# Reordering the SBUF tiles of a split-fp32 graph kernel so that the layer operands share the aggregation operands' address offset

## Chip, cores and metric

One core of one Trainium2 chip. The metric is the device time of one execution in microseconds, as the median of several runs; the kernel before takes 407.08 us (three runs, 406.98 to 407.24).

## What is computed

Two graph branches share one 4096 x 4096 adjacency matrix. The first works on `h = relu(layernorm(x))`, the second on a given `x2`; both are 4096 x 128.

```python
def conv(x, a, eps, W, b):
    ax = a @ x
    h = ax + (1.0 + eps[0]) * ax
    for i in range(3):
        h = relu(h @ W[i].T + b[i])
    return h
h = maximum(layernorm(x), 0.0)
out1, out2 = conv(h, adj, eps1, W1, b1), conv(x2, adj, eps2, W2, b2)
return x + concatenate((out1, out2), axis=1) @ Wm.T + bm
```

All is float32.

## The kernel before

The 4096 output rows are cut into 8 groups of 512. For each group the kernel walks the 4096 inner nodes in 8 adjacency tiles of 128 partitions x 2048 (four blocks of 128 nodes x 512 rows, 1 MB), which SyncE's queue loads into a ring of four slots (`adj_raw`). Full precision is kept by a split: ScalarE copies each tile to `adj_hi` in the fp32r type (L237, L247), VectorE subtracts to get `adj_lo` (L403, L430), and the features are split in the same way once, into `feat_hi` and `feat_lo` (X2 and H halves), which stay in SBUF.

TensorE then adds, for each block and branch, three products into one PSUM bank: hi x hi, lo-feature x hi-tile, hi-feature x lo-tile (`add_blocks`, L579 to L589, the matmul at L586). The features are the stationary operand (128 x 128), the adjacency block is the moving one (128 x 512). One tile is thus 24 matmuls, 12 for X2 and 12 for H. Group 0 and group 1 are interleaved at the start (`ORDER`), with group 0 in `layer_ps` banks, which is why some L586 matmuls bear that name.

The three layers and the merge of a group are laid between the tiles of the next group. When an aggregate or a layer is ready, ScalarE takes it out of PSUM into `act_full` (L283, L288), VectorE splits it into `act_hi` (L410) and `act_lo` (L412), and TensorE multiplies with the split weights `w_hi` and `w_lo` (`product`, L674 to L677, the matmul at L676): three matmuls for each branch, so a **layer group** is six matmuls back to back after the 24 of a tile, and a merge is also six, all into one bank. There are 7 groups x (3 layers + 1 merge) = 28 such groups of six. In the last group of rows the X2 branch runs ahead as three products of three matmuls (L727), between H tiles, and the H branch at the end uses plain fp32 matmuls on halves of 256 columns (`w_raw`, `act_full`, L732, L737, L753). At the very start `first_tile` (L614) works on quarter tiles as they land.

A tile of 24 matmuls waits for its hi and lo splits; a layer product waits for `act_lo_done`. Engines' order of work is written out by hand; the change leaves all of it as it is.

SBUF tiles are allocated one behind the other in the order of the `sb(...)` calls (L61 to L95), each size rounded up to 32 bytes per partition. The first tile, `adj_raw`, begins at byte 0x4080 of each partition. Since the five first big tiles are multiples of 0x800 bytes long, they all begin 0x80 above such a multiple. Then `x2_raw` and `x_raw` follow, then nine small tiles for the statistics (544 bytes in all), and behind these the weights and the activations, which so begin elsewhere:

| tile | address before | address after |
|---|---|---|
| adj_raw, adj_hi, adj_lo | 0x4080, 0xC080, 0x14080 | the same |
| feat_hi, feat_lo | 0x1C080, 0x24080 | 0x20080, 0x28080 |
| x2_raw, x_raw | 0x2C080, 0x2E080 | 0x33080, 0x35080 |
| w_raw, w_hi, w_lo | 0x302A0, 0x312A0, 0x322A0 | 0x30080, 0x31080, 0x32080 |
| warm | 0x332A0 | 0x37080 |
| act_hi, act_lo, act_full | 0x33720, 0x34720, 0x35720 | 0x1C080, 0x1D080, 0x1E080 |
| x_res, y_sb | 0x36720, 0x36F20 | 0x1F080, 0x1F880 |
| statistics, bias and other small tiles | 0x30080 to 0x3029F, 0x336A0 to 0x3371F | 0x37480 to the end |

A block of moving operand is 0x800 bytes, a block of stationary operand 0x200 bytes, so within each tile the offset repeats. Before the change every layer operand lies 0x20 above a multiple of 0x80 (weights 0xA0 above one of 0x200, activations 0x720 above one of 0x800), and every aggregation operand 0x80 above one of 0x200 or 0x800.

Of the kernel before, what the change touches and what calls it, by code (L numbers as in the profile page):

```python
# [17 lines left out]
F32R = mybir.dt.float32r  # L18
# [3 lines left out]
P = 128  # L22
ROWS = 512
# [3 lines left out]
LAYERS = 3  # L27
# [5 lines left out]
def gnn_kernel(nc, adj_tiles, adj_first, adj_next, x, x2, x_t, weights_t, biases, eps, out_t):  # L33
# [4 lines left out]
    MATS = 2 * LAYERS + 2  # L38
# [11 lines left out]
    with ExitStack() as ctx:  # L50
        def sb(name, shape, dt=F32):
            return ctx.enter_context(nc.sbuf_tensor(name, shape, dt))
# [9 lines left out]
        adj_hi = sb("adj_hi", [P, RING, TILE_COLS], F32R)  # L62
        adj_lo = sb("adj_lo", [P, RING, TILE_COLS], F32R)

        feat_hi = sb("feat_hi", [P, 2, KBS * P], F32R)
        feat_lo = sb("feat_lo", [P, 2, KBS * P], F32R)
        x2_raw = sb("x2_raw", [P, STAGE, CHUNK])
        x_raw = sb("x_raw", [P, STAGE, CHUNK])
        stats = sb("stats", [P, BATCH_COLS, 6])
        mean_var = sb("mean_var", [P, BATCH_COLS, 2])  # L70
        variance = sb("variance", [P, BATCH_COLS])
# [4 lines left out]
        rstd = sb("rstd", [P, 2, BATCH_COLS])  # L76
        shift = sb("shift", [P, 2, BATCH_COLS])

        w_raw = sb("w_raw", [P, MATS * P])
        w_hi = sb("w_hi", [P, MATS * P], F32R)  # L80
        w_lo = sb("w_lo", [P, MATS * P], F32R)

        warm = sb("warm", [P, ROWS], mybir.dt.bfloat16)
        act_scratch = sb("act_scratch", [P, 2])

        bias = sb("bias", [P, 2 * LAYERS + 1])
        eps_sb = sb("eps_sb", [P, 2])
        agg_scale = sb("agg_scale", [P, 2])

        act_hi = sb("act_hi", [P, 2, ROWS], F32R)  # L90
        act_lo = sb("act_lo", [P, 2, ROWS], F32R)
        act_full = sb("act_full", [P, 2, ROWS])
        h_full = act_full
        x_res = sb("x_res", [P, ROWS])
        y_sb = sb("y_sb", [P, ROWS])  # L95

        acc = [bank("acc_x2"), bank("acc_h")]
        layer_ps = [[bank(f"layer_ps{i}{b}") for b in (X2, H)] for i in range(2)]
# [693 lines left out]
```

## Time and profile before

| | |
|---|---|
| median of the runs | 407.08 us |
| the profiled execution's own time | 407.35 us |
| its span, first to last instruction | 405.6 us |
| mean granted TensorE clock | 0.999 |
| PE busy | 400.7 us (99%) |
| PEld busy | 326.3 us (80%) |
| DVE busy | 241.2 us (59%) |
| ACT busy | 184.9 us (46%) |
| DMA, mean | 188 GB/s |

PE is TensorE's matmuls, PEld its weight loads, DVE VectorE, ACT ScalarE, SPq and ACTq the queues that issue DMAs. The 1.75 us between span and time lie outside the instructions. Matmuls overlap: one of 512 columns is recorded as 389 ns long or more, while the next one starts some 227 ns after it, so the spacing of the starts is the cost, not the duration. In the chain of waits, read in order of time, a piece's length is the time that it adds to the end.

### The profile page before, as it was taken

How to read it: one execution, taken by the hardware profiler on the slowest of the kernel's cores; microseconds unless marked ns; L12 is line 12 of the kernel's file. 1: busy time of each engine (PE TensorE's matmuls, PEld its weight loads, DVE VectorE, ACT ScalarE, POOL GpSimd, SP SyncE). 2: the span in 40 equal slices, each digit the busy share in tenths (PEclk: the TensorE clock that was granted, in tenths of full speed). 3: DMA queues.
4: the chain of work that ended last, by engine and by line, in shares of the span. 5: the costliest groups of instructions: out<-in, count | busy, mean ns of one | idle time of the engine just before them, and what ended most of it. 6: DMA issues, size and time to landing. Idle time of an engine off the chain costs nothing.

```text
span 405.6 us, 4694 instructions
## 1 busy us (share of the span) xinstructions
PE 400.7 (99%) x1745; PEld 326.3 (80%) x1745; DVE 241.2 (59%) x318; ACT 184.9 (46%) x187; POOL 0.2 (0%) x4
## 2 busy tenths in 40 slices
PE   8999999999999999999999999999999999999997
PEld 3888888888888888888888888888888888888884
DVE  5999865675666526755367535657266562846533
ACT  6879875244355142541623416335163441536212
POOL 0000000000000000000000000000000000000000
PEclk9999999999999999999999999999999999999999
DMA  8997874724652817338172582635625455440100
GB/s 297 418 408 299 294 278 165 305 104 155 230 181 108 287 75 284 130 118 295 61 301 104 172 293 61 250 115 219 235 103 207 162 200 206 120 194 0 53 2 27
DMA packets 15132, 76.19 MB, mean 188 GB/s; under 512 B 1936, under 2 KB 2192, under 8 KB 7312
## 3 DMA queue, kind: packets, MB, share of 16 engines
q1 hardware_dynamic: 12240, 71.18, 47.5%
q10 hardware_dynamic: 2880, 4.86, 3.6%
q8 instruction: 7, 0.11, 0.1%
q14 instruction: 5, 0.04, 0.0%
HBM read 73.93 MB, written 2.10 MB: 187 GB/s over the span
## 4 chain that ended last, share of the span: by engine, by line
PE 97%; DMA 1%; DVE 0%; SPq 0%; ACT 0%; DVEq 0%; issue 0%
PE acc_x L586 38%; PE acc_h L586 38%; PE layer_ps L586 9%; PE layer_ps L676 8%; PE merge_ps L676 2%; PE layer_ps L618 1%; DMA adj_raw<-adj_first 1%; PE layer_ps L732 1%; ACT adj_hi L247 0%; DVE act_full L567 0%; DVE y_sb L572 0%; PE merge_ps L753 0%; PE spare_ps L737 0%; PE merge_ps L737 0%; PE acc_x L732 0%; SPq L188 0%
## 5 line engine op out<-in xcount | busy, mean ns | idle before, releaser
L403 DVE TENSOR_TENSOR adj_lo<-adj_raw,adj_hi 128x2048 fp32r<-128x2048 f32 x48 | 109.4, 2289 | 61.0 <-ACT adj_hi L237 61.0
L237 ACT ACTIVATE adj_hi<-adj_raw 128x2048 fp32r<-128x2048 f32 x48 | 90.4, 1909 | 27.4 <-issue 25.0
L586 PE MATMUL acc_x<-adj_hi,feat_hi 128*128 128x512 f32 x224 | 87.5, 390 | 0.0
L586 PE MATMUL acc_x<-adj_hi,feat_lo 128*128 128x512 f32 x224 | 87.3, 390 | 0.0
L586 PE MATMUL acc_h<-adj_hi,feat_hi 128*128 128x512 f32 x224 | 87.2, 389 | 0.0
L586 PE MATMUL acc_h<-adj_hi,feat_lo 128*128 128x512 f32 x224 | 87.2, 389 | 0.0
L288 ACT ACTIVATE act_full<-layer_ps,bias 128x512 f32<-128x512 f32 x42 | 28.9, 689 | 101.6 <-PE layer_ps L676 101.4
L586 PE MATMUL acc_h<-adj_lo,feat_hi 128*128 128x512 f32 x224 | 60.1, 390 | 0.0
L586 PE MATMUL acc_x<-adj_lo,feat_hi 128*128 128x512 f32 x224 | 60.0, 389 | 0.0
L410 DVE CAST act_hi<-act_full 128x512 fp32r<-128x512 f32 x56 | 23.7, 423 | 54.8 <-ACT act_full L288 54.8
L586 PEld LDWEIGHTS acc_x<-adj_hi,feat_hi 128*128 128x128 f32 x224 | 42.0, 188 | 9.2
L586 PEld LDWEIGHTS acc_x<-adj_hi,feat_lo 128*128 128x128 f32 x224 | 42.1, 188 | 9.1
L586 PEld LDWEIGHTS acc_h<-adj_hi,feat_hi 128*128 128x128 f32 x224 | 42.1, 188 | 8.8
L586 PEld LDWEIGHTS acc_h<-adj_hi,feat_lo 128*128 128x128 f32 x224 | 42.0, 188 | 8.7
L586 PEld LDWEIGHTS acc_x<-adj_lo,feat_hi 128*128 128x128 f32 x224 | 42.0, 188 | 8.7
L586 PEld LDWEIGHTS acc_h<-adj_lo,feat_hi 128*128 128x128 f32 x224 | 42.0, 188 | 8.7
L430 DVE TENSOR_TENSOR adj_lo<-adj_raw,adj_hi 128x2048 fp32r<-128x2048 f32 (+2 forms) x21 | 37.0, 1779 | 9.9 <-ACT adj_hi L247 9.9
L412 DVE TENSOR_TENSOR act_lo<-act_full,act_hi 128x512 fp32r<-128x512 f32 x56 | 38.8, 692 | 1.9
L247 ACT ACTIVATE adj_hi<-adj_raw 128x2048 fp32r<-128x2048 f32 (+2 forms) x21 | 31.3, 1502 | 4.8 <-issue 2.4
L283 ACT ACTIVATE act_full<-acc_x,agg_scale 128x512 f32<-128x512 f32 x6 | 4.1, 690 | 46.7 <-PE acc_x L586 46.7
L586 PE MATMUL layer_ps<-adj_hi,feat_hi 128*128 128x512 f32 x56 | 21.8, 389 | 0.0
L586 PE MATMUL layer_ps<-adj_hi,feat_lo 128*128 128x512 f32 x56 | 21.8, 389 | 0.0
(75 smaller groups left out, 251.1 us busy)
## 6 DMA issues: line engine op xcount, KB each, us to landing
adj_raw<-adj_tiles SPq DMA_DIRECT2D x61, 1024.0 KB, 4.8
x_raw<-x SPq DMA_DIRECT2D x15, 256.0 KB, 7.0
adj_raw<-adj_next SPq DMA_DIRECT2D x4, 512.0 KB, 7.2
x_res<-x_t ACTq DMA_DIRECT2D x8, 256.0 KB, 3.3
y_t<-y_sb ACTq DMA_DIRECT2D x7, 256.0 KB, 2.7
adj_raw<-adj_first SPq DMA_DIRECT2D x4, 256.0 KB, 4.8
w_raw<-weights_t ACTq DMA_DIRECT2D x1, 512.0 KB, 6.2
x_raw<-x ACTq DMA_DIRECT2D x1, 256.0 KB, 3.6
```

Source lines behind the costliest of these rows:

```text
L237: act.activation(adj_hi[:, t % RING, :], adj_raw[:, t % RING, :], ACT.Copy).then_inc(adj_hi_done, 1)
L247: act.activation(adj_hi[:, s % RING, cols], adj_raw[:, s % RING, cols], ACT.Copy).then_inc(adj_hi_done if early is None else early_hi_done, 1)
L283: act.activation(act_full[:, b, :], banks[b][:, :], ACT.Copy, scale=agg_scale[:, b:b + 1]).then_inc(act_full_done, 1)
L288: act.activation(act_full[:, b, :], layer_ps[i % 2][b][:, :], ACT.Relu, bias=layer_bias(i, b)).then_inc(act_full_done, 1)
L403: dve.tensor_tensor(adj_lo[:, t % RING, :], adj_raw[:, t % RING, :], adj_hi[:, t % RING, :], ALU.subtract).then_inc(adj_lo_done, 1)
L410: dve.tensor_copy(act_hi[:, b, :], act_full[:, b, :]).then_inc(act_hi_done, 1)
L412: dve.tensor_tensor(act_lo[:, b, :], act_full[:, b, :], act_hi[:, b, :], ALU.subtract).then_inc(act_lo_done, 1)
L430: dve.tensor_tensor(adj_lo[:, s % RING, cols], adj_raw[:, s % RING, cols], adj_hi[:, s % RING, cols], ALU.subtract).then_inc(adj_lo_done i ...
L586: mm = pe.matmul(banks[b][:, :], feat[:, b, kb * P:(kb + 1) * P], rows, start=(kb == 0 and not lo_tile and feat is feat_hi), stop=(kb == K ...
L618: mm = pe.matmul(first_acc[b][:, :], feat[:, b, kb * P:(kb + 1) * P], adj[:, 0, kb * ROWS:(kb + 1) * ROWS], start=(kb == 0 and feat is fea ...
L676: mm = pe.matmul(out, w, a, start=(n == 0), stop=(n == len(parts) - 1))
L732: pe.matmul(tail_layer_ps[i % 2][half], mat(w_raw, layer_mat(i, H)), act_full[:, H, cols], start=True, stop=True).then_inc(tail_h_layer_do ...
```

## The change

Only the order of the `sb(...)` calls differs. No size, no instruction, no wait and no DMA is added or taken away; the last tile ends at the same byte, 0x37720.

```diff
@@ -62,10 +62,29 @@
         adj_hi = sb("adj_hi", [P, RING, TILE_COLS], F32R)
         adj_lo = sb("adj_lo", [P, RING, TILE_COLS], F32R)
 
+        act_hi = sb("act_hi", [P, 2, ROWS], F32R)
+        act_lo = sb("act_lo", [P, 2, ROWS], F32R)
+        act_full = sb("act_full", [P, 2, ROWS])
+        h_full = act_full
+        x_res = sb("x_res", [P, ROWS])
+        y_sb = sb("y_sb", [P, ROWS])
+
         feat_hi = sb("feat_hi", [P, 2, KBS * P], F32R)
         feat_lo = sb("feat_lo", [P, 2, KBS * P], F32R)
+        w_raw = sb("w_raw", [P, MATS * P])
+        w_hi = sb("w_hi", [P, MATS * P], F32R)
+        w_lo = sb("w_lo", [P, MATS * P], F32R)
+
         x2_raw = sb("x2_raw", [P, STAGE, CHUNK])
         x_raw = sb("x_raw", [P, STAGE, CHUNK])
+
+        warm = sb("warm", [P, ROWS], mybir.dt.bfloat16)
+        act_scratch = sb("act_scratch", [P, 2])
+
+        bias = sb("bias", [P, 2 * LAYERS + 1])
+        eps_sb = sb("eps_sb", [P, 2])
+        agg_scale = sb("agg_scale", [P, 2])
+
         stats = sb("stats", [P, BATCH_COLS, 6])
...
@@ -76,23 +95,6 @@
         shift = sb("shift", [P, 2, BATCH_COLS])
 
-        w_raw = sb("w_raw", [P, MATS * P])
-        w_hi = sb("w_hi", [P, MATS * P], F32R)
-        w_lo = sb("w_lo", [P, MATS * P], F32R)
-
-        warm = sb("warm", [P, ROWS], mybir.dt.bfloat16)
...
-        act_hi = sb("act_hi", [P, 2, ROWS], F32R)
-        act_lo = sb("act_lo", [P, 2, ROWS], F32R)
-        act_full = sb("act_full", [P, 2, ROWS])
-        h_full = act_full
-        x_res = sb("x_res", [P, ROWS])
-        y_sb = sb("y_sb", [P, ROWS])
```

## Rows read from the trace of the kernel before

**Rows 1.** The page: busy time by engine, then the chain by engine

```profile
PE 400.7 (99%) x1745; PEld 326.3 (80%) x1745; DVE 241.2 (59%) x318; ACT 184.9 (46%) x187; POOL 0.2 (0%) x4
...
PE 97%; DMA 1%; DVE 0%; SPq 0%; ACT 0%; DVEq 0%; issue 0%
```

**Rows 2.** Chain in order of time: start us, us, what (x matmuls)

```profile
13.06 2.72 PE acc_x L586 x12
...
40.26 27.20 PE layer_ps L586 x120
...
78.35 1.40 PE layer_ps L676 x6
79.75 2.74 PE acc_x L586 x12
82.48 2.73 PE acc_h L586 x12
85.21 1.40 PE layer_ps L676 x6
...
105.81 2.72 PE acc_x L586 x12
...
387.57 0.70 PE layer_ps L676 x3
388.27 2.76 PE acc_h L586 x12
...
397.20 0.70 PE layer_ps L676 x3
```

**Rows 3.** Timeline of PE, 75 to 81 us: start us, duration us, engine, line, operation

```profile
75.46 0.39 PE L586 MATMUL acc_h<-adj_hi,feat_hi 128*128 128x512 f32 x1
75.68 0.39 PE L586 MATMUL acc_h<-adj_hi,feat_lo 128*128 128x512 f32 x1
...
77.27 1.08 PE L586 MATMUL acc_h<-adj_lo,feat_hi 128*128 128x512 f32 x4
78.18 0.39 PE L676 MATMUL layer_ps<-act_hi,w_hi 128*128 128x512 f32 x1
...
79.58 0.40 PE L586 MATMUL acc_x<-adj_hi,feat_hi 128*128 128x512 f32 x1
...
80.28 0.39 PE L586 MATMUL acc_x<-adj_hi,feat_lo 128*128 128x512 f32 x1
```

**Rows 4.** Timeline of PE in the first tile, same columns

```profile
10.15 1.09 PE L618 MATMUL layer_ps<-adj_lo,feat_hi 128*128 128x512 f32 x4
11.08 0.61 PE L618 MATMUL layer_ps<-adj_hi,feat_hi 128*128 128x512 f32 x2
11.54 0.62 PE L618 MATMUL layer_ps<-adj_lo,feat_hi 128*128 128x512 f32 x2
```

**Rows 5.** Waits: who waited for whom, us in total, times, longest us

```profile
ACT act_full L288 <- PE layer_ps L676: 101.4, 21, 7.3
```

**Rows 6.** Groups by line and form: xcount | busy us, mean ns | idle

```profile
L412 DVE TENSOR_TENSOR act_lo<-act_full,act_hi 128x512 fp32r<-128x512 f32 x56 | 38.8, 692 | 1.9
L430 DVE TENSOR_TENSOR adj_lo<-adj_raw,adj_hi 128x512 fp32r<-128x512 f32 x4 | 2.7, 683 | 0.0
```

**Rows 7.** DMA issues: xcount, KB each, median us to landing

```profile
x_res<-x_t ACTq DMA_DIRECT2D x8, 256.0 KB, 3.3
x_raw<-x ACTq DMA_DIRECT2D x1, 256.0 KB, 3.6
y_t<-y_sb SPq DMA_DIRECT2D x1, 128.0 KB, 2.0
y_t<-y_sb ACTq DMA_DIRECT2D x1, 128.0 KB, 1.8
```

**Rows 8.** Chain in order of time, the tail: start us, us, what

```profile
397.90 0.59 PE layer_ps L732 x2
...
399.05 0.70 PE layer_ps L732 x2
399.75 0.43 PE acc_x L732 x2
400.18 0.43 PE merge_ps L737 x2
```

More of the change, by code:

```diff
@@ L77, in gnn_kernel @@
         shift = sb("shift", [P, 2, BATCH_COLS])
-        w_raw = sb("w_raw", [P, MATS * P])
-        w_hi = sb("w_hi", [P, MATS * P], F32R)
-        w_lo = sb("w_lo", [P, MATS * P], F32R)
-        warm = sb("warm", [P, ROWS], mybir.dt.bfloat16)
[L84 to L88, printed above, removed]
-        act_hi = sb("act_hi", [P, 2, ROWS], F32R)
-        act_lo = sb("act_lo", [P, 2, ROWS], F32R)
-        act_full = sb("act_full", [P, 2, ROWS])
-        h_full = act_full
-        x_res = sb("x_res", [P, ROWS])
-        y_sb = sb("y_sb", [P, ROWS])
         acc = [bank("acc_x2"), bank("acc_h")]
```

## The prediction

> **What bounds the kernel now.** I read the page first. TensorE's matmuls fill 99% of the span and 97% of the chain that ended last, while VectorE is busy 59% and ScalarE 46% [rows 1]. Nothing but TensorE's own pace is left to gain from in the middle of the run. A change that only moves tiles can act in one way: it changes how long one matmul keeps the next one waiting. So the second view is the chain in order of time, where the length of a piece over its number of matmuls is the spacing. A stretch of nothing but aggregation takes 27.20 us for 120 matmuls, and 12 take 2.72 us: 226.67 ns each [rows 2]. A layer group takes 1.40 us for six, which is 233.3 ns each, 6.7 ns more, though the shape and the type are the same [rows 2]. And it isn't only the six: the X2 piece that follows is 2.74 us and the H piece before the next group 2.73 us, where 2.72 is the plain price [rows 2].
>
> The third view shows where these extra nanoseconds stand. The last H matmul ahead of the group has some of them, by the piece of 2.73 us. The six layer matmuls take 78.18 to 79.58, and the next three aggregation matmuls 79.58 to 80.28, 0.70 for three instead of 0.68 [rows 3]. The piece of 2.74 holds no more than that, so from there the plain spacing is back. Some ten matmuls carry the excess, one ahead of the six and three behind, and these four have no layer operand. That speaks for a disturbance of TensorE's operand stream that needs several matmuls to settle, and the start of the run shows the same settling with aggregation operands alone: after real waits, four matmuls take 0.93 us (10.15 to 11.08), the next two 0.46, and only then two take 0.45, which is plain [rows 4].
>
> What causes the disturbance in a layer group? Within the aggregation TensorE changes from the hi to the lo tile, from the X2 to the H half, and from one PSUM bank to another, with waits between, and no piece of 12 gets longer for it [rows 2, 3]. What a layer group has to itself is the place of its operands: 0x20 above a multiple of 0x80, where all aggregation operands lie 0x80 above a multiple of 0x200. The change takes that difference away.
>
> **Sum, part by part.**
>
> 1. *The layer groups.* From 13.06 us, where the first whole tile's chain piece begins, to 397.20 us, where the last product of three begins, there are 384.14 us [rows 2]. They hold 1,512 aggregation matmuls (64 tiles less the first, by 24) and 174 of L676 (28 groups of six and two of three), 1,686 in all. At 226.67 ns these are 382.16 us. The excess is 384.14 - 382.16 = 1.98 us. The check by groups: from 78.35 to 105.81 there are four periods of 30 matmuls, 27.46 us for 120, against 27.20 for the plain 120; with the late start of the first that is 0.27 for four, 0.067 each, and 28 x 0.067 = 1.88. The products of three cost 0.70 - 0.68 and then 2.76 - 2.72 in the piece behind, 0.06 with rounding, twice: 0.12. Together 2.00. If address offset is the whole cause, the change returns 1.98 us. If it isn't, it returns nothing. These are the two ends; I take 1.98, since the aggregation rows are the nearest: same form, same engine, back to back, and after the change the same offsets.
>
> 2. *The last product of three* (397.20) gains up to 0.02 us, but the first H layer behind it also waits for VectorE's first half. I count 0, bounded by 0.02.
>
> 3. *VectorE and ScalarE work on moved tiles.* The subtraction into act_lo takes 692 ns, the one of the same size into adj_lo 683 [rows 6], so 9 ns may fall away. In the middle that's hidden: ScalarE waits 101.4 us for layer products [rows 5], so the splits are ready long before TensorE asks. If that cover were gone, the 9 ns would count once for each of the 56 splits, 0.5 us, and as a gain. In the tail some four elementwise steps lie on the chain: a gain of 4 x 9 = 36 ns at most, 0 at least. I take 0.
>
> 4. *fp32 matmuls of the tail.* They already read misplaced operands (w_raw, act_full), and two of them take 0.43 us, 215 ns each [rows 8], with no tail of slow ones behind. There is nothing to gain: 0. This is also the best evidence against my reading, though the form differs (256 columns, plain fp32, two recorded instructions for each matmul).
>
> 5. *DMAs.* The loads of x_res and the stores of y_sb change their SBUF start from 0x20 to 0x80 above a multiple of 0x100. None but the final two stores is waited for on the chain. Their price is bounded by the two 256 KB loads through ScalarE's queue, 3.3 us at the old kind of place and 3.6 at the new (x_raw, though amid the opening crowd of loads) [rows 7]: up to 0.3 for 256 KB, 0.15 for one of 128. The scatter of the two stores, 2.0 and 1.8, is the bound for a gain, 0.2. I take 0, since the bytes are the same. The other loads keep their offset (adj_raw, x2_raw, x_raw) or have tens of us of slack (weights). No queue is moved past.
>
> 6. *Opening.* The ring, x_raw and x2_raw keep their offsets, `warm` and the statistics tiles move, but the chain there is a load, a split and first_tile's waits: 0.
>
> Sum: 407.35 (the profiled execution's own time) - 1.98 = 405.37, span 403.6. The median of the runs stands 0.27 below that execution, so the forecast is 407.08 - 1.98 = **405.1 us**, 0.49% faster.
>
> A rule of the Trainium skill speaks against this. The page "SBUF — State Buffer" gives, in its section on the two separate sides, 16-byte cachelines as what an access pays for. A start at 0x20 is as good as one at 0x80 by that, since both begin a line and both streams cross the same number of them. By it alone term 1 would be 0 and the time stays 407.1. The trace shows the excess but not its cause, so it doesn't settle the rule. Another page, "DMA: Bandwidth & Descriptors", section "How a descriptor splits into AXI transactions", lets a transfer start at the 256-byte boundary below its address: 1,024 bytes from 0x20 span 33 beats of 32 bytes, from 0x80 36. By it the final stores get a little slower, a few hundredths of a us as an estimate, so term 5 would be a small loss. No row here shows it.
>
> **Rivals.**
>
> *A. No change* (the disturbance comes from something else in a layer group). Two products with a new start, another writer of the operand, weights from another tile: any of these would stay. For it: the tail's fp32 matmuls pay nothing for the same offset, and aggregation matmuls with good offsets are slow too behind a group [rows 3, 8]. Against it: the merge has one product of six where a layer has two of three, and both cost 1.40 and the same slow piece behind. Bank changes and waits in the aggregation cost nothing. Time 407.1, chance 0.13. The cacheline rule above leads here.
>
> *B. Half.* The layer matmuls themselves reach 226.67, but the change of tile still disturbs the stream and its settling stays, or the reverse. Six at plain spacing return 28 x 40 ns = 1.1 us; the settling alone is 28 x 27 ns = 0.8. Time 406.0 to 406.3, chance 0.10.
>
> *C. Slower.* feat_hi and feat_lo move up by 0x4000, and act_hi, act_lo and act_full now lie right behind adj_lo. If what counts is not the offset but which region stationary and moving operand are read from together while ScalarE and VectorE write, the aggregation's 1,512 matmuls, now undisturbed, could get the excess. Place: every L586 matmul. Price: up to 6.7 ns each, 10.1 us. The turning point is 1.98 / 1,512 = 1.3 ns a matmul where the group gain is had, and 0.5 ns where it isn't. A third of the price without the group gain gives 410.4. For it only: nothing in the trace shows the new places. Against it: the four ring slots and the eight blocks in each feature half lie at many distances from one another, and every tile of 12 takes 2.72 [rows 2]. Chance 0.05.
>
> **How the numbers follow.** My case has 0.72, A 0.13, B 0.10, C 0.05. A measurement of this kernel can tell some 0.2%, 0.8 us, from no change, so my case and all but the edge of B count as faster: 0.80. The same within 0.2%: A and that edge, 0.15. Slower: 0.05. The range's low end is 405.1 less 0.04 (elementwise), 0.2 (stores) and the runs' scatter of 0.1, rounded: 404.8. The high end takes B in, 406.3. Left out are A and C, 0.18.
>
> **What would show it.** Right: the chain has 1.36 us for each six L676 matmuls and 2.72 in the pieces before and behind, the timeline steps of 0.227 straight through a group, a lone L676 matmul is recorded as long as a plain one, and the span is 403.6. B: 1.36 for six but 2.74 behind, or the reverse. A: 1.40 and 2.74 as before. C: 12 matmuls over 2.72 far from any group. The forecast is wrong in its mechanism if the time falls while the groups keep 1.40, and in its size if the opening or the stores move by over 0.2.

## The result and the profile after

The kernel after takes 405.0 us in the median (404.82 to 405.24, six runs) against 407.05 for the one before in the same comparison. The ratio is 0.9951, 95% interval 0.9941 to 0.9961: 0.49% faster, where 405.1 was forecast.

The page of the kernel after, for [rows 1]; two more lines of source shift all line numbers by two, so L586 is L588 now and L676 is L678:

```profile
span 403.2 us, 4694 instructions
...
PE 399.1 (99%) x1745; PEld 326.5 (81%) x1745; DVE 241.2 (60%) x318; ACT 184.9 (46%) x187; POOL 0.2 (0%) x4
...
PE 99%; DVE 0%; DVEq 0%; issue 0%
```

The same instructions, the same engine on the chain, 2.4 us less span. Where they went stands in the chain in order of time (start us, us, what), for [rows 2]:

```profile
12.72 2.72 PE acc_x L588 x12
...
39.92 27.20 PE layer_ps L588 x120
...
75.28 2.72 PE acc_h L588 x12
78.00 1.36 PE layer_ps L678 x6
79.36 2.72 PE acc_x L588 x12
...
385.36 0.68 PE layer_ps L678 x3
386.04 2.72 PE acc_h L588 x12
...
394.88 0.68 PE layer_ps L678 x3
395.56 0.61 PE layer_ps L734 x2
```

Plain aggregation is untouched: 27.20 us for 120, as before. A layer group is 1.36 instead of 1.40, the piece behind it 2.72 instead of 2.74, the piece ahead 2.72 instead of 2.73. The stretch from the first whole tile to the last product of three is 394.88 - 12.72 = 382.16 us, against 384.14 before, and 382.16 is to the last digit what 1,686 matmuls at the plain spacing come to. The timeline shows no seam at all: the layer matmuls are recorded as 389 ns long, like any other, where before they were 393 to 400. In the groups by line and form (columns as in [rows 6]), one of the three forms:

```profile
L678 PE MATMUL layer_ps<-act_hi,w_hi 128*128 128x512 f32 x45 | 17.5, 389 | 0.0
```

The profiled execution itself took 405.04 us, 2.31 less than that of before. 1.98 of it is the above; 0.34 is the opening, where the chain reaches the first whole tile at 12.72 instead of 13.06 us; the quarter tiles of the opening landed after 4.3 us in the median, not 4.8 as before. The median of the runs, 2.05 lower, says that this part is mostly scatter.

### The profile page after: what moved, and what is told of

The parts are those of the page before. It is cut to its first block, busy times and chain, and to the rows that moved or that the text cites. A ratio compares the mean times of both kernels' runs of the same rounds, so it can differ in the third digit from the quotient of the medians.

```text
span 403.2 us, 4694 instructions
## 1 busy us (share of the span) xinstructions
PE 399.1 (99%) x1745; PEld 326.5 (81%) x1745; DVE 241.2 (60%) x318; ACT 184.9 (46%) x187; POOL 0.2 (0%) x4
## 4 chain that ended last, share of the span: by engine, by line
PE 99%; DVE 0%; DVEq 0%; issue 0%
PE acc_x L588 38%; PE acc_h L588 38%; PE layer_ps L588 9%; PE layer_ps L678 8%; PE merge_ps L678 2%; PE layer_ps L620 2%; PE merge_ps L594 1%; PE layer_ps L734 1%; DVE act_full L569 0%; DVE y_sb L574 0%; PE merge_ps L755 0%; PE spare_ps L739 0%; PE merge_ps L739 0%; PE acc_x L734 0%; DVEq L50 0%
## 5 line engine op out<-in xcount | busy, mean ns | idle before, releaser
L588 PE MATMUL acc_x<-adj_hi,feat_hi 128*128 128x512 f32 x224 | 87.1, 389 | 0.0
L588 PE MATMUL acc_x<-adj_hi,feat_lo 128*128 128x512 f32 x224 | 87.1, 389 | 0.0
L588 PE MATMUL acc_h<-adj_hi,feat_hi 128*128 128x512 f32 x224 | 87.1, 389 | 0.0
L588 PE MATMUL acc_h<-adj_hi,feat_lo 128*128 128x512 f32 x224 | 87.1, 389 | 0.0
L588 PE MATMUL acc_x<-adj_lo,feat_hi 128*128 128x512 f32 x224 | 60.0, 389 | 0.0
L588 PE MATMUL acc_h<-adj_lo,feat_hi 128*128 128x512 f32 x224 | 59.9, 389 | 0.0
L588 PEld LDWEIGHTS acc_h<-adj_hi,feat_hi 128*128 128x128 f32 x224 | 42.1, 188 | 8.7
L588 PEld LDWEIGHTS acc_x<-adj_hi,feat_hi 128*128 128x128 f32 x224 | 42.1, 188 | 8.8
L588 PEld LDWEIGHTS acc_h<-adj_lo,feat_hi 128*128 128x128 f32 x224 | 42.0, 188 | 8.8
L588 PEld LDWEIGHTS acc_x<-adj_lo,feat_hi 128*128 128x128 f32 x224 | 42.0, 188 | 8.7
L588 PEld LDWEIGHTS acc_x<-adj_hi,feat_lo 128*128 128x128 f32 x224 | 42.0, 188 | 8.7
L588 PEld LDWEIGHTS acc_h<-adj_hi,feat_lo 128*128 128x128 f32 x224 | 42.0, 188 | 8.7
L588 PE MATMUL layer_ps<-adj_hi,feat_hi 128*128 128x512 f32 x56 | 21.8, 389 | 0.0
L588 PE MATMUL layer_ps<-adj_hi,feat_lo 128*128 128x512 f32 x56 | 21.8, 389 | 0.0
```

Source lines behind the costliest of these rows:

```text
L588: mm = pe.matmul(banks[b][:, :], feat[:, b, kb * P:(kb + 1) * P], rows, start=(kb == 0 and not lo_tile and feat is feat_hi), stop=(kb == K ...
```

## The experiments

So the layout pays. Whether it pays for the reason given is another matter. Four theories:

- **Offset**: a TensorE operand that begins 0x20 above a multiple of 0x80 is bad by itself.
- **Region**: the layer tiles profit from lying next to the aggregation's.
- **Pair**: what counts is how far apart the starts of moving and stationary operand are, in their low bits.
- **Change**: what counts is that an operand's offset differs from that of the matmul before.

All edits are padding tiles in the list of `sb(...)` calls (in numbers 9 and 10 also longer ring slots), of the new order unless said otherwise. They are shown in part; `...` marks what is left out. "Group cost" below is the piece ahead, the six and the piece behind, less 6.80 us for 30 plain matmuls.

### 1. Padding in the old order

```diff
+        sb("pad0", [P, 0x60 // 4])
         w_raw = sb("w_raw", [P, MATS * P])
```

> The order of before, with 0x60 bytes of padding ahead of w_raw: weights begin 0x100 above a multiple of 0x200, activations 0x780 above one of 0x800, all layer operands on a multiple of 0x80, in the old region. Offset theory (what counts is the start against a multiple of 0x80 or less): layer groups 1.36 us, the next piece 2.72, time 405.1. Region theory (what counts is that the layer tiles moved next to the aggregation's): 1.40 and 2.74 as before, 407.1. If the offset must be the same to 0x800 and not only to 0x80: also 407.1, with 1.40.

406.33 us, ratio 0.9980 (0.9970 to 0.9989). None of the numbers on record: a third of the gain. The chain in order of time:

```profile
75.10 2.73 PE acc_h L587 x12
77.83 1.40 PE layer_ps L677 x6
79.23 2.72 PE acc_x L587 x12
```

Group cost 0.05 us, where before it is 0.07. Being on a multiple of 0x80 isn't enough, so the offset theory in its simplest form falls.

### 2 and 3. One operand alone

```diff
+        sb("pad0", [P, 0x20 // 4])
         act_hi = sb("act_hi", [P, 2, ROWS], F32R)
...
+        sb("pad1", [P, 0x7E0 // 4])
         feat_hi = sb("feat_hi", [P, 2, KBS * P], F32R)
```

> The new order with only the activations (moving operand of the layers, and x_res, y_sb) 0x20 higher, 0xA0 above a multiple of 0x800; weights and features at 0x80. Offset theory, moving operand at fault: layer groups 1.40 us again, 407.1. Offset theory, stationary operand at fault: 1.36 and 405.1. Both at fault in part: 1.38, 406. Region theory: 405.1.

```diff
+        sb("pad0", [P, 0x20 // 4])
         w_raw = sb("w_raw", [P, MATS * P])
...
+        sb("pad1", [P, 0x7E0 // 4])
         x2_raw = sb("x2_raw", [P, STAGE, CHUNK])
```

> The new order with only the weights (stationary operand of the layers) 0x20 higher, activations at 0x80. Moving operand at fault: 1.36 us for six and 405.1. Stationary at fault: 1.40 and 407.1. Both in part: 1.38 and 406. Region theory: 405.1.

Activations alone: 407.01 us, ratio 0.9996 (0.9986 to 1.0005), the whole gain gone. Weights alone: 406.38 us, ratio 0.9983 (0.9973 to 0.9993), two thirds of it gone. Both operands matter, and the region theory, which had 405.1 for both, is out. The chain in order of time with the activations off:

```profile
75.32 2.72 PE acc_h L590 x12
78.04 1.40 PE layer_ps L680 x6
79.44 2.75 PE acc_x L590 x12
```

And with the weights off:

```profile
75.24 2.73 PE acc_h L590 x12
77.97 1.40 PE layer_ps L680 x6
79.36 2.72 PE acc_x L590 x12
```

The small difference in where the cost stands tells most. With the activations off, the piece ahead of the group is plain, and the cost stands in the six and behind them. With the weights off, the piece ahead already has it and the piece behind is plain, though the last matmul ahead reads nothing but aggregation tiles. In the timeline of PE (columns as in [rows 3]) the last four H matmuls and the first layer matmul, with the activations off:

```profile
76.97 1.07 PE L590 MATMUL acc_h<-adj_lo,feat_hi 128*128 128x512 f32 x4
77.88 0.40 PE L680 MATMUL layer_ps<-act_hi,w_hi 128*128 128x512 f32 x1
```

The same with the weights off:

```profile
76.89 1.08 PE L590 MATMUL acc_h<-adj_lo,feat_hi 128*128 128x512 f32 x4
77.80 0.39 PE L680 MATMUL layer_ps<-act_hi,w_hi 128*128 128x512 f32 x1
```

The step is clearer in nanoseconds. By the starts in the two traces, averaged over the 28 groups of six, the first layer matmul begins 226.7 ns after the last H matmul with the activations off, which is plain, and only the second comes late, after 235.8. With the weights off the first comes 235.0 ns after the last H matmul. What happens during that H matmul is the load of the group's first weights. With the weights off the last H matmul starts at 77.80 - 0.235 = 77.57 us, and so does this load (timeline of PEld, TensorE's weight loads, same columns):

```profile
77.57 0.19 PEld L680 LDWEIGHTS layer_ps<-act_hi,w_hi 128*128 128x128 f32 x1
```

So the pair that matters seems to be the moving operand of one matmul and the stationary operand of the next, which are read at the same time.

### 4. Everything shifted alike

```diff
+        sb("pad0", [P, 0x20 // 4])
         adj_raw = sb("adj_raw", [P, RING, TILE_COLS])
```

> The new order with 0x20 of padding ahead of all tiles, so that aggregation and layer operands alike lie 0xA0 above a multiple of 0x200 or 0x800. If only a change of offset from one matmul to the next disturbs: everything plain, 12 matmuls 2.72 us, 405.1. If an offset of 0x20 is bad by itself: every one of some 1,700 matmuls pays, at 6.7 ns each 12 take 2.80 us and the time is 416.4; a smaller steady price p ns gives 405.1 + 1.7p.

405.03 us, ratio 0.9946 (0.9930 to 0.9963), and every piece plain:

```profile
75.29 2.72 PE acc_h L589 x12
78.01 1.36 PE layer_ps L679 x6
79.37 2.72 PE acc_x L589 x12
```

An offset 0x20 above a multiple of 0x80 costs nothing by itself. What counts is not where an operand lies but how it lies to the others.

### 5. Both layer operands shifted, the pair kept

```diff
+        sb("pad0", [P, 0x20 // 4])
         act_hi = sb("act_hi", [P, 2, ROWS], F32R)
...
+        sb("pad2", [P, 0x20 // 4])
         w_raw = sb("w_raw", [P, MATS * P])
```

(with 0x1E0 and 0x5E0 bytes behind them, so that features and all later tiles keep their offset to 0x200)

> The new order with both layer operands 0x20 higher (activations 0xA0 above a multiple of 0x800, weights 0xA0 above one of 0x200), the aggregation's at 0x80. The pair theory (what counts is the distance between the starts of the moving and the stationary operand of one matmul): nothing changes within a pair, so 1.36 us for six and 405.0. The change theory (what counts is that an operand's offset differs from that of the matmul before): both change at the group's start and end, 1.38 to 1.40 and 406.4 to 407.1, as with either alone.

406.35 us, ratio 0.9983 (0.9973 to 0.9992). The chain:

```profile
75.78 2.73 PE acc_h L592 x12
78.51 1.38 PE layer_ps L682 x6
79.89 2.73 PE acc_x L592 x12
```

0.04 us a group, the least so far but not nothing. The pair theory had 405.0 here: keeping the pair within a matmul isn't enough. At the group's start and end a stationary operand of one kind is read beside a moving one of the other. The start agrees with that: the first layer matmul comes 235.0 ns after the last H matmul, as with the weights alone. The end doesn't show it: the first matmul behind the group comes after 229.2 ns, where number 2, with the same moving operand there, has 235.0. The experiment doesn't tell this reading from the change theory.

### 6. The ring shifted under the aggregation

```diff
+        sb("pad0", [P, 0x20 // 4])
         adj_raw = sb("adj_raw", [P, RING, TILE_COLS])
...
+        sb("pad1", [P, 0x7E0 // 4])
         act_hi = sb("act_hi", [P, 2, ROWS], F32R)
```

> The new order with the moving operand of the aggregation 0x20 higher (ring at 0xA0, features at 0x80), the layer operands both at 0x80. Steady-price theory (a pair at an odd distance costs each time): 1,512 matmuls pay 4 to 7 ns each, 411 to 415 us, layer groups 1.36 us. Change theory (a price only where the offset changes, then settled): aggregation stays at 2.72 us for 12 away from groups, the groups have 1.38 to 1.40, 406.4 to 407.1. With the pair theory and settling the same as the change theory.

416.44 us, ratio 1.0229 (1.0212 to 1.0246): 2.3% slower by 32 bytes. The chain:

```profile
12.74 2.80 PE acc_x L590 x12
...
40.74 28.00 PE layer_ps L590 x120
...
77.14 2.80 PE acc_h L590 x12
79.94 1.39 PE layer_ps L680 x6
81.33 2.80 PE acc_x L590 x12
...
405.93 0.70 PE layer_ps L680 x3
```

The 120 matmuls of plain aggregation take 28.00 us instead of 27.20, 233.3 ns each, and it never settles. The change theory alone is out: it had 2.72 here, since within the aggregation the offsets don't change. A pair 0x20 apart pays in the steady state, 6.7 ns a matmul, 1,512 x 6.67 = 10.1 us, and the whole stretch is 405.93 - 12.74 = 393.19, 11.0 more than plain. The time lies above the 411 to 415 us that I expected: I had put the layer groups at 1.36, but even a group whose own operands fit is 1.39 in these surroundings, which is most of the other 0.9 us.

### 7 and 8. Larger shifts of the activations

Like number 2, with 0x200 and 0x100 in place of 0x20 and the padding behind filled up to 0x800.

> The new order with the activations 0x200 higher (0x280 above a multiple of 0x800, 0x80 above one of 0x200). If the offset counts to 0x200 or less for moving operands: 1.36 us for six, 405.0. If it counts to 0x400 or 0x800, as the change's words have it: a disturbance, 1.38 to 1.40 us, 406.4 to 407.1.

> The new order with the activations 0x100 higher (0x180 above a multiple of 0x800). If the offset counts to 0x100 only: 1.36 us and 405.0. If it counts to 0x200 or more: 1.38 to 1.40 us, 406.4 to 407.1. The first experiment had weights 0x80 and activations 0x100 away from the aggregation's offsets together, 406.3; if this one is plain, the 0x80 of the weights was its whole cause.

405.03 us, ratio 0.9952 (0.9936 to 0.9969), and 405.16 us, ratio 0.9951 (0.9935 to 0.9968). Both have 1.36 for six and 2.72 beside them; the chain with 0x100:

```profile
75.38 2.72 PE acc_h L590 x12
78.10 1.36 PE layer_ps L680 x6
79.46 2.72 PE acc_x L590 x12
```

The activations need not agree with the ring to 0x800; 0x100 does. In the first experiment, then, the activations, 0x100 away as counted to 0x200, were in order, and the weights, 0x80 away, were the whole price.

### 9 and 10. All distances in two kernels

```diff
-        adj_hi = sb("adj_hi", [P, RING, TILE_COLS], F32R)
-        adj_lo = sb("adj_lo", [P, RING, TILE_COLS], F32R)
+        adj_hi = sb("adj_hi", [P, RING, TILE_COLS + 8], F32R)
+        sb("pad1", [P, 0x80 // 4])
+        adj_lo = sb("adj_lo", [P, RING, TILE_COLS + 8], F32R)
...
```

Each slot of the ring begins 0x20 further against the features, and padding ahead of act_hi brings all later tiles back to 0x80 above a multiple of 0x800; the two instructions that fill whole slots write their first 2,048 columns, as before. The second kernel has another 0x80 ahead of adj_hi.

> The new order with each slot of adj_hi and adj_lo 0x20 further: slot 0 to 3 of the ring have the moving operand 0x00, 0x20, 0x40 and 0x60 away from the stationary one's offset, counted to 0x100; layer operands both at 0x80. A tile is 24 matmuls, two chain pieces of 12, so each distance is read alone. Distance theory, every distance but 0 costs one step of 6.67 ns: slot 0 has 2.72 us for 12, the others 2.80; three tiles of four pay 0.16, 7.6 us in all, 412.6. If only 0x20 and 0x60 pay (a line of 0x40 bytes counts): 408.9. If the price grows with the distance: pieces of 2.80, 2.88, 2.96.

> The same with 0x80 more: distances 0x80, 0xA0, 0xC0, 0xE0 in slots 0 to 3. Every distance but 0 costs one step: 2.80 us in all pieces, 415. If 0x80 and 0xC0 are free: their pieces 2.72. If some distance is better than 0, its pieces lie under 2.72, and a kernel with that distance throughout would beat both; I expect none.

413.38 us (two runs, 411.89 and 414.87, so its ratio of 1.0156 reaches from 1.0068 to 1.0243) and 416.28 us (two runs), ratio 1.0227 (1.0195 to 1.0259). The times say little here, the pieces all. (The 408.9 that I gave for two paying slots of four is summed wrongly: 32 tiles at 0.16 make 410.1.) First kernel, in this order slots 1, 2, 3 and 0, distances 0x20, 0x40, 0x60 and 0:

```profile
106.58 2.80 PE acc_x L590 x12
...
116.32 2.75 PE acc_h L590 x12
...
123.25 2.80 PE acc_h L590 x12
...
130.16 2.72 PE acc_h L590 x12
```

Second kernel, slots 0 to 3, distances 0x80, 0xA0, 0xC0 and 0xE0:

```profile
104.94 2.80 PE acc_h L591 x12
107.74 2.80 PE acc_x L591 x12
110.54 2.82 PE acc_h L591 x12
...
117.52 2.80 PE acc_h L591 x12
...
124.50 2.80 PE acc_h L591 x12
```

Distance 0 is the only plain one. 0x40 pays a third (2.75, some 2.4 ns a matmul), all others about 6.7 ns, 0xA0 a little more. No distance tried, in steps of 0x20, is better than 0, so no layout of this kind is seen that beats the kernel after.

### 11. The old order with two pads

```diff
+        sb("pad0", [P, 0xE0 // 4])
         w_raw = sb("w_raw", [P, MATS * P])
...
+        sb("pad1", [P, 0x80 // 4])
         act_hi = sb("act_hi", [P, 2, ROWS], F32R)
```

> The order of before, untouched, with 0xE0 bytes ahead of w_raw and 0x80 ahead of act_hi: weights 0x180 above a multiple of 0x200, activations 0x80 above one of 0x800, so every TensorE operand lies 0x80 above a multiple of 0x100, in the old regions. Theory as it now stands (moving and next stationary operand must begin alike counted to 0x100, and nothing else): 1.36 us for six, 2.72 beside them, 405.0. Region theory: 1.40 and 407.0. If weights must agree to 0x200: a price as for weights alone, 406.4.

404.97 us, ratio 0.9952 (0.9935 to 0.9968). The chain:

```profile
75.27 2.72 PE acc_h L588 x12
77.99 1.36 PE layer_ps L678 x6
79.35 2.72 PE acc_x L588 x12
```

The order of the tiles does nothing; 352 bytes of padding in the old order do all. Weights 0x180 above a multiple of 0x200 are as good as at 0x80, so 0x100 is enough for them too.

### 12. Activations 0x40 away

Like number 2, with 0x40.

> The new order with only the activations 0x40 higher. By the steady price that the slots showed for a distance of 0x40 (2.747 us for 12 where 2.72 is plain, 2.3 ns each) six layer matmuls cost 14 ns more, 28 groups 0.4 us, and with some settling behind them 405.4 to 405.8. If the disturbance of a group is the same whatever the distance: 1.40 us and 407.0, as with 0x20.

407.43 us, ratio 1.0009 (1.0000 to 1.0019). A miss: the distance that is cheap in the steady state is the dearest in a group.

```profile
77.95 1.39 PE layer_ps L680 x6
79.34 2.77 PE acc_x L590 x12
```

The six cost 0.03, the twelve behind them 0.05, though those read fitting operands again. Most of this group's price falls behind it, while the stream settles, and that can't be read from the steady price.

## Why the prediction was right

**The layer groups (term 1)** carried it all: the stretch after is the 382.16 us that was worked out. The way to it was sound: the same instruction form, at two spacings, in one kernel, with nothing else on the chain.

**The cause** was half right. "What a layer group has to itself is the place of its operands" held, and so did that the change takes a difference to the aggregation away. But the prediction measured that difference against multiples of 0x80, and its terms 3 and 4 treat the old place as bad in itself ("misplaced operands"). That did not hold: with all tiles 0x20 above a multiple of 0x80, nothing is lost (experiment 4). In the kernel before, weights (0xA0) and activations (0x720, so 0x20 to 0x100) lie 0x80 from each other and each off the aggregation's 0x80. The forecast came out since the change puts all on one footing, and the other footing tried does as well; in this part it had luck. Had the layout been forecast by the multiple of 0x80, experiment 1 (all on such multiples) would have been put at 405.1, 1.2 us too low.

**Settling** was read rightly from [rows 3, 4]: matmuls with fitting operands are slow for a while after a disturbance. Experiments 2 and 12 show it again, 0.03 and 0.05 us behind the group. The one slow matmul ahead of the group is another matter. The prediction counted it with the disturbance because it has "no layer operand", but the group's first weights are loaded during it, and it is slow only where they are off (experiments 2 and 3).

**The last product (term 2)** is 0.68 instead of 0.70, and the plain fp32 piece behind it 0.61 instead of 0.59 [rows 8]: given back at once, as counted.

**VectorE (term 3)**: the 9 ns between act_lo and adj_lo, which I set as a bound, have nothing to do with offset. act_lo still takes 692 ns:

```profile
L414 DVE TENSOR_TENSOR act_lo<-act_full,act_hi 128x512 fp32r<-128x512 f32 x56 | 38.8, 692 | 1.9
```

**Plain fp32 (term 4)** kept 0.43 us for two, and it would in any of these layouts. The tail reads w_raw as stationary and act_full as moving operand. They begin 0x80 apart, counted to 0x100, in the kernel before, alike in the one after, 0x20 apart in experiment 2 and 0x40 in experiment 12, and the pieces are the same. From the chain of experiment 2:

```profile
399.43 0.43 PE acc_x L736 x2
399.86 0.43 PE merge_ps L741 x2
```

In the timelines of these four kernels the starts are 215 to 216 ns apart there, wherever no wait stands between. So these matmuls, plain fp32 on 256 columns, don't have the step at all. The prediction called them the best evidence against its reading; what they show is that the step is not common to all forms of matmul.

**DMAs (term 5)**: x_res lands after 3.3 us as before, and the stores in 2.0 and 1.8 [rows 7]. The few hundredths that the Trainium skill's page "DMA: Bandwidth & Descriptors", section "How a descriptor splits into AXI transactions", led me to for the stores can't be seen at this resolution; both directions of my bound were unused.

**The opening (term 6)**, taken as 0, moved by 0.34 us in the profiled execution. It moves between kernels whose load targets and aggregation tiles lie the same, too: the chain reaches the first whole tile at 13.06 us in the kernel before, at 12.54 in the first experiment and at 12.71 in the eleventh. So I take it for the scatter of the first loads; the median of six runs leaves 0.07 for it.

**The rivals.** No change (A) and half (B) didn't come. The slower case (C) named a wrong mechanism, the region, which experiments 2, 3 and 11 exclude. But its price, up to 6.7 ns on each of 1,512 aggregation matmuls, exists: experiment 6 has it, for a distance of 0x20 between ring and features. A layout change made without looking at the aggregation could have cost 11 us as easily as this one gained 2.

**The cacheline rule** of the Trainium skill, "SBUF — State Buffer", in the section on the two separate sides, as the prediction read it, gives no effect for a start moved by a multiple of 16 bytes. Experiments 2, 3 and 6 contradict that reading for TensorE's two operands together. Experiment 4 agrees with it: with all starts moved alike there is no price. The same page of the Trainium skill, in its section "Who interferes with whom", gives TensorE two independent read ports and says that it never waits on anyone. Whether it waits on another engine isn't tried here. But how its own two operands lie to each other changes its pace, by 6.7 ns in 226.7 (experiments 4 and 6). That the two reads get in each other's way would explain it; no run shows the place where they would.

**Open.** Why the distance counts to 0x100, what the step of 6.7 ns is, and why settling costs 0.03 us behind one group and 0.05 behind another isn't shown. That the moving operand of one matmul and the stationary one of the next form the pair rests on where the price begins in experiments 2 and 3, and the end of the group in experiment 5 doesn't bear it out; it wasn't tried by itself, for example with alternating offsets in the weights. Plain fp32 on 256 columns has no step (term 4); whether the type or the shape spares it isn't shown, and bf16 wasn't tried.

## What to carry to other kernels

Where TensorE runs back to back and matmuls of the same shape have two spacings, look at the addresses of the moving and the stationary tiles. Place all of them alike to 0x100, with a pad of a few bytes behind small tiles, and look above all at the pair that runs most often. Here both common offsets tried, 0x80 and 0xA0, would do. This is shown for fp32r matmuls of 128 x 512 alone. Read spacing from the chain in order of time, not from busy shares: TensorE is 99% busy before and after.

## What the runs showed of the hardware that was not expected

- A shift of the ring by 32 bytes against the features takes the kernel after from 405.0 to 416.44 us, 2.8%, without any change in what runs; that is 2.3% over the kernel before (407.00 in that comparison).
- In the steady state a matmul of 128 x 512 in fp32r starts every 226.7 ns with moving and stationary operand alike to 0x100, about 229 at a distance of 0x40, and about 233 to 234 at the other distances tried (multiples of 0x20; experiments 6, 9 and 10).
- A short excursion of six matmuls costs 0.04 to 0.08 us in all, and part of it falls on matmuls behind it that are in order.
- Plain fp32 matmuls of 256 columns start 215 to 217 ns apart at all four distances that the runs have, 0, 0x20, 0x40 and 0x80.
- VectorE's and ScalarE's times did not react to any of these offsets: the subtraction into act_lo takes 692 or 693 ns in every run, the copy of a whole tile into adj_hi 1.91 us. The landings of x_res (3.2 to 3.6 us) and of the two last stores (1.8 to 2.0) scatter without following the offset.
